# Feed-forward part: chunks in the outer loop, eight heads' split weights held in SBUF, gelu in PSUM, and the results turned back beside later chunks

### Which function is being tuned?

```python
# x (16, 224, 2048); ctx (16, 750, 512); up (16, 128, 512); down (16, 512, 128); perm: permutation of 2048
x = x + tanh(g_xattn) * attention(layernorm(x), ctx, ctx, mask)      # 32 query heads, 8 key/value heads
x = x + tanh(g_ffn) * ffn(layernorm(x), up, down, perm)

def ffn(x, up, down, perm):
    t = x.reshape(3584, 2048)[:, perm].reshape(3584, 16, 128)
    t = gelu(einsum('bhd,hdm->bhm', t, up))
    t = einsum('bhm,hmd->bhd', t, down)
    return t.reshape(3584, 2048)[:, argsort(perm)].reshape(16, 224, 2048)
```

### Which lines change?

The chunks become the outer loop within a pass. There are two passes of 64 units: heads 0 to 7 over all eight chunks, then heads 8 to 15. The split weights of eight heads are held. Rows are gathered and scattered for each unit (128 x 448 instead of 128 x 3584), four units ahead, in a ring of eight. The scratch tensors are one for each chunk. Gelu writes over its PSUM input (three such tiles instead of two), and the high and low parts are made from PSUM. ScalarE makes the high part of the weights, VectorE the low part of up, GpSimd the low part of down. From unit 75 on, each unit has two groups of four transposes of results whose chunk is finished; ScalarE and VectorE copy them out, SyncE stores them. `transpose_back` is gone. All loops are unrolled. The row numbers are made ready on GpSimd early in attention.

```diff
-        feed_forward(nc, up, down, perm, consts, x1t_dram, stat_dram, zt_dram)
-        transpose_back(nc, consts, zt_dram, out)
+        feed_forward(nc, up, down, consts, x1t_dram, stat_dram, zt_dram, out)
...
+    HELD = 8
     UNITS = H * NC
+    PASS = HELD * NC
+    RING = 8
+    ZF, ZT = 8, 4
+    ZROWS = COLS // ZT
+    ZBEGIN = 11
+    ITEMS = NC * 2 * ZT
...
+        def head_of(k):
+            return k // PASS * HELD + k % HELD
+        def chunk_of(k):
+            return k % PASS // HELD
+        def heads_cut_at(k):
+            if k < HELD - 2:
+                return (k + 2,)
+            return (k - (PASS - HELD + 2) + HELD,) if 0 <= k - (PASS - HELD + 2) < HELD else ()
+        def groups_at(k, part):
+            n = (k - PASS - ZBEGIN) * 2 + part
+            return (n,) if 0 <= n < ITEMS * 2 else ()
+        def item(w):
+            return w // (2 * ZT), w // ZT % 2, w % ZT
+        LATE = [n for n in range(ITEMS * 2) if n >= (UNITS - PASS - ZBEGIN) * 2]
...
 # SyncE
+            def load_z(c, fh):
+                if fh == 0:
+                    for e in range(HELD):
+                        sp.wait_ge(scattered[e], 16 * (NC + c + 1))
+                if c > 0:
+                    sp.wait_ge(z_turned, ((c - 1) * 2 + fh + 1) * ZT * 2)
+                sp.dma_start(z_in[fh][:, :, :],
+                             zt_dram[c].rearrange("(f p) c -> p f c", p=P)[:, fh * ZF:(fh + 1) * ZF, :]
+                             ).then_inc(z_loaded[fh], 16)
+            def store_item(w):
+                c, fh, i = item(w)
+                sp.wait_ge(z_act, w + 1)
+                sp.wait_ge(z_dve, w + 1)
...
+            for c in range(NC):
+                load_z(c, 0)
+                load_z(c, 1)
+                for w in range(c * 2 * ZT, (c + 1) * 2 * ZT):
+                    store_item(w)
...
 # GpSimd
+            deviation(0)
+            for k in range(4):
+                gather(k)
+            for c in range(1, NC):
+                deviation(c)
+            cut_down(0)
+            normalize(0)
+            cut_down(1)
+            normalize(1)
+            normalize(2)
+            for k in range(UNITS):
+                if k >= 2:
+                    scatter(k - 2)
+                if k + 4 < UNITS:
+                    gather(k + 4)
+                for head in heads_cut_at(k):
+                    cut_down(head)
+                if k + 3 < UNITS:
+                    normalize(k + 3)
...
 # TensorE
+            def turn(n):
+                c, fh, i = item(n // 2)
+                pe.wait_ge(z_loaded[fh], 16 * (c + 1))
+                if n >= 1:
+                    pe.wait_ge((z_dve, z_act)[n & 1], (n + 1) // 2)
+                for f in range(4):
+                    last = pe.transpose(z_ps[0:ZROWS, f * P:(f + 1) * P],
+                                        z_in[fh][:, (n & 1) * 4 + f, i * ZROWS:(i + 1) * ZROWS], ident[:, :])
+                last.then_inc(z_turned, 1)
+            for k in range(UNITS + 1):
+                for part in range(2):
+                    if k < UNITS:
+                        go_up(k, part)
+                    if k >= 1:
+                        go_down(k - 1, part)
+                    if k < UNITS:
+                        for n in groups_at(k, part):
+                            turn(n)
+            for n in LATE:
+                turn(n)
...
 # ScalarE
-                    act.activation(hid[par][:, at, :], up_ps[half][:, :, 0:COLS], ACT.Gelu).then_inc(gelu_done, 1)
+                    act.activation(held, held, ACT.Gelu).then_inc(gelu_done, 1)
...
-                    act.activation(hid_hi[par][:, at, :], hid[par][:, at, :], ACT.Copy).then_inc(hid_hi_done, 1)
+                    act.activation(hid_hi[par][:, at, :], held, ACT.Copy).then_inc(hid_hi_done, 1)
...
 # VectorE
-                    dve.tensor_tensor(hid_lo[par][:, at, :], hid[par][:, at, :], hid_hi[par][:, at, :].bitcast(F32),
-                                      ALU.subtract).then_inc(hid_lo_done, 1)
+                dve.tensor_tensor(hid_lo[k & 1][:, at, :], up_ps[q % 3][:, :, 0:COLS],
+                                  hid_hi[k & 1][:, at, :].bitcast(F32), ALU.subtract).then_inc(hid_lo_done, 1)
...
+            for k in range(UNITS):
+                cut_hidden(k, 0)
+                if k >= 1:
+                    result(k - 1)
+                cut_hidden(k, 1)
+                for n in groups_at(k, 1):
+                    z_copy_dve(dve, n)
+                for head in heads_cut_at(k):
+                    cut_up(head)
+                if k + 2 < UNITS:
+                    cut_x(k + 2)
```

More of the change, by code:

```diff
@@ L66, in build @@
 def build(nc, x, ctx_in, mask, g_x, g_f, up, down, perm, out):
[L67 to L68 removed]
+    x1t_dram = [nc.dram_tensor(f"x1t_scratch{c}", [D, COLS], F32).ap() for c in range(NC)]
+    zt_dram = [nc.dram_tensor(f"zt_scratch{c}", [D, COLS], F32).ap() for c in range(NC)]
     stat_dram = nc.dram_tensor("stat_scratch", [2, ROWS], F32).ap()
@@ L94, in attention @@
     mask_view = mask.rearrange("(p j) t -> p j t", j=NJ)
-    x1t_view = x1t_dram.rearrange("(n gg r d) c -> n gg d r c", n=NPAIR, gg=2, r=NR)
+    x1t_view = [t.rearrange("(n gg r d) c -> n gg d r c", n=NPAIR, gg=2, r=NR) for t in x1t_dram]
     with ExitStack() as es:
@@ L396, in period @@
                     split_queries(u + 1, 1 - slot)
+                if u == 2:
+                    pool.wait_ge(perm_in, 16)
+                    for head in range(H):
+                        pool.tensor_copy(consts["rows_of"][head][:, :], perm_sb[:, head:head + 1]).then_inc(rows_set, 1)
             deviation(0)
@@ L775, in feed_forward, with row_of, load_weights @@
         z_done = sem("z_done")
-        pool_passed = sem("ff_pool_passed")
-        block = es.enter_context(nc.Block())
[L780 to L796, removed]
+        z_loaded = [sem(f"z_loaded{i}") for i in range(2)]
+        z_turned = sem("z_turned")
+        z_act = sem("z_act")
+        z_dve = sem("z_dve")
+        z_stored = [sem(f"z_stored{i}") for i in range(4)]
+        block = es.enter_context(nc.Block())
+        def head_of(k):
+            return k // PASS * HELD + k % HELD
+        def chunk_of(k):
+            return k % PASS // HELD
+        def row_of(k):
+            return k // HELD
+        def heads_cut_at(k):
[8 more added lines that the diff above has]
+        LATE = [n for n in range(ITEMS * 2) if n >= (UNITS - PASS - ZBEGIN) * 2]
         @block.sync
         def _(sp):
-            sp.dma_start(perm_sb[:, :], perm.rearrange("(h p) -> p h", p=P), allow_slow_non_contiguous=True).then_inc(perm_in, 16)
-            def load_weights(head, hh):
+            def load_weights(head):
+                hh = head & 1
+                if head >= 2:
+                    sp.wait_ge(w_hi_done, 2 * (head - 1))
+                    sp.wait_ge(w_lo_up, head - 1)
+                    sp.wait_ge(w_lo_down, head - 1)
                 sp.dma_start(w_raw[hh][:, 0:M], up[head]).then_inc(weights_in[hh], 16)
@@ L808, in tile_rows, with store_stats @@
                 return t[0:PJ, c * BC * NJ:(c + 1) * BC * NJ].rearrange("p (b j) -> p b j", j=NJ)
-            load_weights(0, 0)
-            for c in range(NC):
+            def store_stats(c):
                 sp.wait_ge(deviated, c + 1)
@@ L816, in _, with load_stats @@
                                  allow_slow_non_contiguous=True).then_inc(stat_stored, 16)
+            def load_stats(row):
+                c, s = row % NC, row & 1
                 sp.wait_ge(stat_stored, 32 * (c + 1))
-                if c > 0:
[L819 to L827, removed]
+                if row >= 2:
+                    sp.wait_ge(x_normed, (row - 1) * HELD)
+                for k, t in enumerate((mean_w, rstd_w)):
+                    sp.dma_start(t[s][:, :], stat_dram[k][c * COLS:(c + 1) * COLS].partition_broadcast(P)
+                                 ).then_inc(stats_in[s], 16)
@@ new lines, in load_z @@
+            def load_z(c, fh):
+                if fh == 0:
+                    for e in range(HELD):
+                        sp.wait_ge(scattered[e], 16 * (NC + c + 1))
+                if c > 0:
+                    sp.wait_ge(z_turned, ((c - 1) * 2 + fh + 1) * ZT * 2)
[6 more added lines that the diff above has]
+                sp.wait_ge(z_dve, w + 1)
+                first, last = i * ZROWS, (i + 1) * ZROWS
+                for blk in range(first // PJ, -(-last // PJ)):
+                    r0, r1 = max(first, blk * PJ), min(last, (blk + 1) * PJ)
+                    b, j = divmod(blk, NJ)
+                    sp.dma_start(out_view[c * BC + b, j][r0 - blk * PJ:r1 - blk * PJ, fh * ZF * P:(fh + 1) * ZF * P],
+                                 z_out[w % 4][r0 - first:r1 - first, :]).then_inc(z_stored[w % 4], 16)
@@ new lines, in stores_of @@
+            def stores_of(w):
+                c, fh, i = item(w)
+                return -(-((i + 1) * ZROWS) // PJ) - i * ZROWS // PJ
+            load_weights(0)
```

(225 more changed lines are left out.)

163 lines of the change are left out of this document (45 added, 118 removed).

### Where does the old version spend its time?

One profiled execution on the slowest core, in us unless ns is written; L12 is line 12 of the kernel. 1 busy time (PEld: TensorE's weight loads), 2 busy tenths in 40 slices (PEclk: granted clock), 3 DMA queues, 4 the chain that ended last, 5 costly groups with the idle time before them and its releaser, 6 DMA issues. The chain is left out here.

```text
span 2934.6 us, 66646 instructions
## 1 busy us (share of the span) xinstructions
PE 2608.8 (89%) x23812; PEld 1925.4 (66%) x23812; DVE 2216.8 (76%) x4099; ACT 1924.3 (66%) x3679; POOL 1415.5 (48%) x1055
## 2 busy tenths in 40 slices
PE   4999999999999999999999999936888888889654
PEld 3666666666666666666666666625777777778554
DVE  3878878778787787887887878734999999999422
ACT  2777777777777777777777777713565656656311
POOL 3454444444444444444444444335767677676200
PEclk9999999999999999999999999967999999999867
DMA  8142332413324323244133232122213222221499
GB/s 119 35 67 46 68 62 50 70 44 68 69 43 71 60 53 66 48 64 73 39 74 60 52 64 49 27 65 77 105 68 114 82 89 82 89 102 62 147 354 344
DMA packets 607363, 243.83 MB, mean 83 GB/s; under 512 B 448880, under 2 KB 597232, under 8 KB 599280
## 3 DMA queue, kind: packets, MB, share of 16 engines
q1 hardware_dynamic: 597104, 152.08, 26.3%
q0 software_dynamic: 4608, 58.72, 5.1%
q10 hardware_dynamic: 5376, 29.37, 2.6%
HBM read 151.99 MB, written 88.11 MB: 82 GB/s over the span
## 5 line engine op out<-in xcount | busy, mean ns | idle before, releaser
L616 DVE CUSTOM_DVE_ANT_0 neg_scores<-s_ps,mask_sb 128x750 f32<-128x750 f32 x896 | 809.0, 934 | 388.9 <-PE s_ps L424 388.2
L535 ACT ACTIVATE probs_t<-pt_ps 125x384 f32<-125x384 f32 x1344 | 606.5, 485 | 398.1 <-PE pt_ps L434 397.4
L463 PE MATMUL o_ps<-probs_t,values 125*64 125x512 f32 (+1 forms) x3072 | 675.6, 554 | 1.0 <-ACT probs_t L535 1.0
L434 PEld LDWEIGHTS pt_ps<-ident,probs_b 64*125 64x125 f32 x5376 | 329.7, 186 | 310.3 <-issue 310.3
L979 ACT ACTIVATE hid<-up_ps 128x896 f32<-128x896 f32 x256 | 235.6, 920 | 353.5 <-PE up_ps L944 327.6
L366 POOL TENSOR_TENSOR att<-att,row_inv 128x512 f32<-128x512 f32 (+1 forms) x128 | 123.8, 967 | 702.1 <-DVE row_inv L642 636.6
L526 ACT ACTIVATE probs_a<-neg_scores,neg_max 128x750 f32<-128x750 f32 x448 | 411.9, 919 | 59.4 <-DVE neg_max L616 39.9
L1004 DVE TENSOR_TENSOR hid_lo<-hid,hid_hi 128x896 fp32r<-128x896 f32 x256 | 409.9, 1641 | 47.0 <-ACT hid_hi L985 45.7
L526 ACT ACTIVATE probs_b<-neg_scores,neg_max 128x750 f32<-128x750 f32 x448 | 407.9, 911 | 19.2 <-DVE neg_max L616 18.8
L434 PE MATMUL pt_ps<-ident,probs_b 64*125 64x64 f32 x5376 | 391.3, 279 | 2.4 <-issue 2.4
L434 PEld LDWEIGHTS pt_ps<-ident,probs_a 64*125 64x125 f32 x5376 | 335.6, 186 | 76.8 <-issue 63.1
(11 more groups left out here) (81 smaller groups left out, 4075.2 us busy)
## 6 DMA issues: line engine op xcount, KB each, us to landing
x_raw<-in_x_dram SPq DMA_DIRECT2D x256, 112.0 KB, 3.8
x1t_scratch<-x1t_sb SPq DMA_DIRECT2D x128, 224.0 KB, 3.2
z_in<-zt_scratch SPq DMA_DIRECT2D x28, 1024.0 KB, 16.4
out_dram<-z_out ACTq DMA_DIRECT2D x112, 256.0 KB, 6.3
values<-in_ctx_dram SPq DMA_DIRECT2D x64, 375.0 KB
keys<-in_ctx_dram SPq DMA_DIRECT2D x256, 92.0 KB
keys<-in_ctx_dram SPq DMA_DIRECT2D x256, 1.8 KB
w_raw<-in_L_ffn_up_dram SPq DMA_DIRECT2D x16, 256.0 KB, 2.8
```

The costliest lines, as they stand in the source:

```text
L434: last = pe.transpose(pt_ps[pt_bank(gg, half)][0:TT, t * DH:(t + 1) * DH], src[rows, t * TT:(t + 1) * TT], ident[rows, rows])
L463: last = pe.matmul(o_ps[rows, 0:width], values[slot][:, t, rows], probs_t[c][gg][:, :, t, :], start=(t == 0), stop=(t == NT - 1))
L535: act.activation(probs_part(j, gg, half), turned_part(gg, half), ACT.Copy).then_inc(pt_act, 1)
L616: dve.tensor_tensor_reduce(out=neg_scores[gg][:, :], in0=s_ps[gg][:, 0:T], in1=mask_sb[:, j, :], scale=-1.0, scalar=3.0e38, op0=ALU.add, o ...
```

### How fast was the old version?

| what | value |
|---|---|
| median of three runs | 2935.19 us (2931.3 to 2936.57) |
| the profiled execution: time, span | 2936.36 us, 2934.6 us |
| mean granted TensorE clock | 0.965 |
| busy over the span: PE, DVE, ACT, POOL | 89%, 76%, 66%, 48% |
| first matmul of the feed-forward part starts | 1967.87 us |
| last gated result on DVE starts | 2752.0 us |
| first and last load of z_in start | 2763.1 us, 2907.7 us |
| indirect DMAs: gathers, scatters | 16, 16 |
| z_in loads, from issue to landing (min, median, max) | 7.3, 16.4, 20.3 us |

### Faster or slower?

New time over old: 0.9659, so faster.

The kernel after took 2834.64 us, the median of 4 runs (2827.86 to 2839.87), against 2934.56 us before (the median of 4). The ratio is 0.9659, with a 95% interval of 0.9634 to 0.9684: 100 us less. The profiled execution took 2837.9 us, with a span of 2836.1 us and a mean granted clock of 0.965, as before.

A forecast was written before the change was run, and what follows sets the result against it. GpSimd was to bound units without transposes, TensorE those with them. First matmul near 1971 us, plus 60, 362, 8 and 315, gave 2716 us; stalls of 56 and a tail of 58 made 2830 us, 8 times in 10 within 2780 to 2890.

The forecast's parts named there:

- the hidden stretch: Turning results back, a separate stretch of some 180 us before, expected to hide beside matmuls and to be what pays.
- VectorE sets the pace before, and its low part from PSUM will take 1.1 us instead of 1.68: Feed-forward units: VectorE busy 561 of 600 us before; with the low part read from PSUM it falls below 5 us.
- Without transposes GpSimd sets the pace, at 5.4 us: Units without transposes: a gather, a scatter and two passes on GpSimd take 5.4 us; 67 units, 362 us.
- With transposes TensorE needs 5.95 us: Units with transposes: 24 matmuls at about 5.1 us plus eight transposes at about 0.11 us each; 53 units, 315 us.
- A stall of about 8 us at each of seven chunk borders, 56 us: Chunk borders: SyncE issues the result load behind the previous chunk's stores, TensorE arrives some 3 us later; 56 us.
- The unit terms: Feed-forward part: 67 units at 5.4 us, 362 us, and 53 units at 5.95 us, 315 us.
- The start: First matmul near 1971 us, then eight units slowed by weight loads and splits, 60 us.
- the tail: End of the kernel: the last chunk's scatter, load, 22 groups through a single PSUM bank, and stores; about 58 us.
- The second weight split: Between the 67 and the 53 units: the second split of the weights, 8 us.
- What pays is the separate stretch of turning back, less these stalls: End stretch of some 180 us at 352 GB/s, now hidden beside matmuls, is the gain, less the border stalls of 56 us.

### Why the time was predicted within 5 us, and which steps of it were wrong

The main cause of the gain is the faster feed-forward part, and not the hidden stretch. With the results turned back behind the matmuls as before, and everything else of the change kept, the kernel took 2836.76 us (0.9683 of before, 0.9666 to 0.9701); with the whole change it took 2834.64 us (0.9659, 0.9634 to 0.9684). Hiding took 128 us off the end (from the last result, 182.0 to 53.7 us) and put 130 us between the units, 91 of them where TensorE waited for the loads of results and started slowly behind them.

- "VectorE sets the pace before, and its low part from PSUM will take 1.1 us instead of 1.68": held, 1.08 us. Putting the hidden values back into SBUF, in the kernel that turns back behind the matmuls, took 2898.7 us in one execution, 62 us more, so this is some 62 of the 100 us. The reason isn't PSUM's speed: the instruction takes a median of 1.08 us from either memory. From SBUF about one in each unit up to the 46th was held up beside GpSimd's passes and took 2.0 to 3.7 us, and 43 us of the loss lie there; from PSUM it never took longer than 1.09 us. In the later units of that run it took 1.08 us from SBUF too and VectorE's high part of x 1.35 instead of 1.11 us, and there the other 20 us were lost. The Trainium skill, page "SBUF — State Buffer", section "Who interferes with whom", says that a VectorE instruction with two SBUF inputs contends with a GpSimd one that reads SBUF, and one with at most one SBUF input outside the two-port modes doesn't. The trace agrees, with 1072 to 1094 ns for all 256 from PSUM. The Trainium skill, page "VectorE: DVE Perf Modes", section "Rules for kernel authors", offers two ways for elementwise work on a matmul's output: to read it from PSUM, or to copy it to SBUF first where many operations follow. Here the first paid, by the same 62 us.
- The other 38 us weren't taken apart further. Before, the units started slowly, since each chunk of the first head waited for its own mean and deviation (33 us of GpSimd's time up to the ninth result); the ninth result came at 2064.9 us. With hidden values in SBUF but chunks outside and eight heads held it came at 2046.9 us, 18 us sooner; the other 119 units took 668 us instead of 687. What was changed along with these wasn't tried alone either: row numbers made ready in attention, weight splits spread over three engines, unrolled loops.
- "Without transposes GpSimd sets the pace, at 5.4 us": the place was nearly right, the size wasn't. With four matmuls fewer in a unit these units stayed at 5.11 us, so TensorE doesn't bind. VectorE and GpSimd both run without a gap and hold each other up. Over 67 units the term was 19 us too large. GpSimd's indirect DMAs were priced right: 0.97 to 1.18 us each for rows of 1.8 KB, where 14 KB took 1.06 us.
- "With transposes TensorE needs 5.95 us": measured 5.79 us, 8 us less over 53 units. The engine was right: in the trace TensorE has no gap in these units, and the others wait. The 24 matmuls were priced too high, at 5.1 us; they start 0.205 us apart, which makes 4.9 us. The transposes were priced right, 0.11 us each. With 20 matmuls instead of 24 the unit still took 5.69 us, as TensorE then waited for VectorE's copy out of the single PSUM bank of the transposes: a second limit lies 0.1 us below the first.
- "A stall of about 8 us at each of seven chunk borders, 56 us": this is the term that was most wrong in size. Why there is a stall was right: asking for the load two units sooner took the time to 2757.08 us, 78 us less. The sum was 91 us. The forecast had TensorE reach the transposes 3 us behind the issue of the load; it came 1.6 to 2.7 us ahead of it, and the wait ended 9.1 to 10.3 us behind the issue, so that TensorE stood idle for 11.6 us on average at six borders. On top came about 2 us in which the clock was at 1.2 GHz and the other engines filled up again: 13.9 us a border, and 7.7 us at the first load.
- The unit terms were 27 us too large and the stalls 35 us too small. That these nearly cancelled is luck; with either error alone the total would have been some 30 us off.
- The start (60 us for eight units; the ninth result came at 2035.9 us) and the tail (58 us; 53.7 from the last result) held. The second weight split cost 13 us instead of 8.
- "What pays is the separate stretch of turning back, less these stalls": this failed. By the forecast's own terms, hiding would bring 180 us less a tail of 58, 56 of stalls and 29 of slower units, so some 37 us, and the faster units the larger part, some 65 us. Measured, the kernel without hiding was 2 us from the kernel with it, so hiding brought nothing clear of noise and the faster units all of the 100 us. It pays once the wait is short: with the load asked for two units sooner the hidden form beats the separate one by 80 us.

### What carries over to other kernels?

Before hiding a stage beside another, write down for each border when its load can be issued and when its consumer comes; a load that stands behind stores in one engine's program can cost all that hiding gives, and moving that one line was worth 78 us. Price such a wait by the distance between results across it and not by the idle time alone: 13.9 us a border here, where TensorE's idle time was 11.6 us on average, as the clock falls and the pipeline refills. And where VectorE and GpSimd both work from SBUF, an operand left in PSUM frees that instruction: VectorE's subtraction took 1.08 us every time, while its two instructions that read SBUF alone still took 1.11 and 1.46 us beside GpSimd's passes and 0.38 and 0.63 us away from them.

### What did the runs show of the hardware?

- The same instructions settle into different rhythms. With the hidden values in SBUF the units took 5.91 us up to the 46th and 5.36 us in nearly all later ones, with the same program for each. With the load asked for two units sooner, units 46 to 56 ran at 4.86 us, against 5.11 us before them. There VectorE's two instructions on x fell beside GpSimd's indirect DMAs and not beside its passes and took 0.38 and 0.62 us, and TensorE had no gap: 24 matmuls 0.20 us apart take 4.86 us.
- The work that is held up changed sides. Before, GpSimd's passes took 1.47 and 1.57 us on average and VectorE's low part of x 1.02 us; after, in the units without transposes, GpSimd's took 1.17 and 1.25 us and the low part of x 1.59 us.
- An indirect DMA of 128 rows holds GpSimd for about 1 us whether a row has 1.8 or 14 KB; it landed 2.9 us after its issue instead of 7.0 us.
